# Four-block graph network: the gathered tile's six products at its own place in a step, in place of one run of 24 a group

## What was changed

In an expert pass TensorE no longer skips the first three tiles of a group. It waits for each tile's gather, does the tile's six products at its own place in the step, and counts `tiles_done` up by one at once. The wait for the free PSUM buffer stays at the group's first tile.

```diff
@@ def tile(i, k) of TensorE: after pe.wait_ge(added, ...) at q == 0
-                            burst = width == H
-                            if burst and q < GROUP - 1:
-                                return
-                            for j in range(k - q if burst else k, k + 1):
-                                pe.wait_ge(gathered[j], i * 16 + 16)
-                                hot = onehot[:, g // 2, j % HALF, :]
-                                for a in range(width // D):
-                                    for c in range(PARTS):
-                                        lo = c * width + a * D
-                                        last = tile_sum(sums[:, g % 2, a * WIN:(a + 1) * WIN], ring[:, j, lo:lo + D],
-                                                        hot, j % GROUP == 0 and a == 0 and c == 0, j % GROUP == GROUP - 1)
-                            if q == GROUP - 1:
-                                last.then_inc(tiles_done, GROUP)
+                            pe.wait_ge(gathered[k], i * 16 + 16)
+                            hot = onehot[:, g // 2, k % HALF, :]
+                            for a in range(width // D):
+                                for c in range(PARTS):
+                                    lo = c * width + a * D
+                                    last = tile_sum(sums[:, g % 2, a * WIN:(a + 1) * WIN], ring[:, k, lo:lo + D],
+                                                    hot, q == 0 and a == 0 and c == 0, q == GROUP - 1)
+                            last.then_inc(tiles_done, 1)
```

## What the kernel has to compute

```python
h = x @ W_in + b_in                                   # 6250 x 256
for l in range(3):
    agg = segment_sum(h[src], dst, N) / deg           # gather 106250 rows of 256, sum by target
    logits = concatenate([h, agg]) @ router_W[l] + router_b[l]
    gates  = softmax of the top 2 of 8, zero elsewhere
    weak   = relu(agg @ weak_W[l][e] + weak_b[l][e])                       # 4 experts
    strong = relu(agg @ strong_W1[l][e] + b1) @ strong_W2[l][e] + b2       # 4 experts, 256-512-256
    conf   = sigmoid(h @ conf_W[l] + conf_b[l])
    h = h + conf * sum_e gate_e * expert_e
return h @ W_out + b_out
```

## Baseline

| | us |
|---|---|
| median of 3 runs | 7331.28 (7327.61 to 7331.8) |
| profiled execution, its own time | 7331.52 |
| profiled execution, its span | 7329.8 |
| TensorE busy | 6427.5 (88%) |
| TensorE weight loads | 4784.5 (65%) |
| VectorE busy | 4192.2 (57%) |
| ScalarE busy | 2138.7 (29%) |
| GpSimd busy | 3340.4 (46%) |
| the products of the sums, L788, 14976 | 560.0 |

### Its profile

One profiled execution on the slowest core, in us unless ns is written; L12 is line 12 of the kernel. 1 busy time (PEld: TensorE's weight loads), 2 busy tenths in 40 slices (PEclk: granted clock), 3 DMA queues, 4 the chain that ended last, 5 costly groups with the idle time before them and its releaser, 6 DMA issues. The chain is left out here.

```text
span 7329.8 us, 152713 instructions
## 1 busy us (share of the span) xinstructions
PE 6427.5 (88%) x51092; PEld 4784.5 (65%) x51092; DVE 4192.2 (57%) x11398; ACT 2138.7 (29%) x6589; POOL 3340.4 (46%) x3379
## 2 busy tenths in 40 slices
PE   0688884999999799999799999878888869899899
PEld 0355552788887688888588888656666635555455
DVE  5899994565665466666466666577777722212111
ACT  1444441233332233333244444322222200000000
POOL 0000001777775677777477777377777710000000
PEclk6899997999999899999899999955555579999899
DMA  3343343666665666666566666355555556466564
GB/s 98 91 129 103 120 128 106 200 186 186 187 184 150 190 186 187 184 188 186 153 178 178 178 177 178 111 144 150 150 149 149 148 180 197 148 207 196 174 193 157
DMA packets 708778, 1188.75 MB, mean 162 GB/s; under 512 B 252351, under 2 KB 508387, under 8 KB 705952
## 3 DMA queue, kind: packets, MB, share of 16 engines
q0 software_dynamic: 200640, 601.97, 29.6%
q1 hardware_dynamic: 460576, 447.39, 20.0%
q10 hardware_dynamic: 46784, 129.65, 5.0%
HBM read 990.30 MB, written 188.45 MB: 161 GB/s over the span
## 5 line engine op out<-in xcount | busy, mean ns | idle before, releaser
L625 POOL DMA_INDIRECT ring<-parts,idx x2496 | 2448.4, 981 | 983.4 <-issue 714.3
L2268 PE MATMUL agg_ps<-sheet,big 128*128 128x448 f16 x6174 | 1197.0, 354 | 35.9 <-DMA sheet<-adj 35.9
L1290 PEld LDWEIGHTS hid<-agg,big 128*128 128x128 f32 x9408 | 1113.1, 192 | 51.1 <-issue 36.9
L1290 PE MATMUL hid<-agg,big 128*128 128x128 f32 x9408 | 1133.6, 275 | 0.0
L1251 PE MATMUL y<-big,strong 128*128 128x256 f32 x4704 | 1120.2, 386 | 3.9 <-issue 3.9
L625 POOL DMA_INDIRECT ring<-rows_yh,idx x832 | 840.7, 1011 | 355.0 <-issue 249.0
L2268 PEld LDWEIGHTS agg_ps<-sheet,big 128*128 128x128 bf16 x6174 | 606.2, 99 | 585.0 <-DMA sheet<-adj 38.1
L1251 PEld LDWEIGHTS y<-big,strong 128*128 128x128 f32 x4704 | 859.7, 190 | 103.0 <-issue 4.4
L2078 POOL MEMSET acc<- 128x6400 f32 x4 | 21.7, 5431 | 1971.2 <-POOLq L85 1521.0
L1174 ACT ACTIVATE strong<-hid,s_b 128x128 f32<-128x128 f32 x2352 | 668.6, 367 | 800.6 <-PE hid L1290 798.2
L758 DVE TENSOR_TENSOR acc<-acc,sums 128x128 f32 x624 | 180.4, 289 | 965.2 <-PE sums L788 787.2
(11 more groups left out here) (371 smaller groups left out, 8326.3 us busy)
## 6 DMA issues: line engine op xcount, KB each, us to landing
sheet<-adj SPq DMA_DIRECT2D x294, 784.0 KB, 4.2
ring<-parts,idx POOLq DMA_INDIRECT x2496
adj<-big ACTq DMA_DIRECT2D x7, 5488.0 KB
adj<-acc ACTq DMA_DIRECT2D x7, 5488.0 KB
hp<-parts SPq DMA_DIRECT2D x147, 192.0 KB
relb<-rel_rows ACTq DMA_DIRECT2D x106, 256.0 KB
parts<-cut SPq DMA_DIRECT2D x99, 192.0 KB, 1.8
h<-rows SPq DMA_DIRECT2D x147, 128.0 KB
```

Source lines behind the costliest of these rows:

```text
L625: nc.gpsimd.indirect_dma_start(ring[:, k, 0:YH] if edge_net else ring[:, k, :], None, table, bass.IndirectOffsetOnAxis(ap=idx[:, h, c:c + ...
L1290: ins = nc.tensor.matmul(p["hid"][:, bank_at, j * P:(j + 1) * P], w["s1"][:, k, e, j * P:(j + 1) * P], s["agg"][:, k, :], start=(k == 0), ...
L2268: last = nc.tensor.matmul(ps[:, g % 2, 0:HALF_COLS], now[:, b, c, :], sheet[:, k, s * HALF_COLS:(s + 1) * HALF_COLS], start=(b == 0 and c ...
```

## A guess before measuring

The prediction took TensorE to bound the expert passes. Added turns of 58 to 69 us plus 8 us in the last pass summed to 66 to 77 us; a little less gave 7388 us, range 7335 to 7415.

## Measured

Slower: a run takes 0.67% more time than it did.

| | before | after |
|---|---|---|
| median, 8 runs each | 7330.59 us | 7381.21 us |
| span of the profiled execution | 7329.8 us | 7380.3 us |
| first product of the sums to the first product of the next layer | 3510.5 us | 3566.0 us |
| TensorE busy in that stretch | 3340.9 us | 3399.4 us |

The kernel is slower: the ratio is 1.0067, with a 95% interval of 1.0056 to 1.0078, which is 50.6 us by the medians. The predicted 7388 us lies 7 us above the measured time, and the range of 7335 to 7415 us holds it.

The account below looks back on a forecast made before the run.

Parts of the forecast that it names:

- TensorE sets the pace, so its stream is paid in full: In the three expert passes TensorE is busy 500 of 500 us, so added work is paid in full.
- 0.08 us a turn, from the first fp32 weight load: At each turn from short bf16 products to fp32 expert work, an unhidden first fp32 weight load costs about 0.08 us.
- Five costly turns more a block, the sixth free: In 48 steps of each of three passes, six new turns, one perhaps free: 58 us, up to 69 with it.
- Two more places in the last pass, 8 us on top: In the last pass, two more places of expert work in each of 48 steps add 8 us of turns.
- Most of GpSimd's wait for slots was to go: Over all three passes, most of GpSimd's 79.5 us wait for ring slots goes, and nothing of it reaches the end.
- A little off for the rounded starts: A little is taken off the summed 66 to 77 us, as 0.08 us is a difference of rounded starts.

## Afterwards

### Why the time rose as forecast, and which terms missed

**The main cause.** Each added turn from short bf16 products to fp32 expert work leaves part of the first fp32 weight load open on a saturated TensorE: 0.08 us a turn. Where the kernel before did the 24 short products of four tiles in one run, the kernel after does six at a time between the pieces of expert work, and has about five such turns more in each of 144 blocks. In the expert passes TensorE's busy time rose by 58.5 us and their length by 55.5 us; the median rose by 50.6 us. Two further kernels had one bf16 product of 256 columns added to each tile. With that product between the short products and the fp32 work, instead of ahead of the short ones, the kernel took 105 us less (7532.38 us, not 7637.68 us), and the runs of fp32 products behind it fell from 1.81 to 1.73 us and from 1.87 to 1.79 us. With the products in one run as before, but the semaphore `tiles_done` counted up per tile, the kernel took 7324.15 us beside 7326.18 us, so the counting isn't the cause.

**TensorE sets the pace, so its stream is paid in full: right.** It is busy for 500 of 500 us in both windows away from the pass boundaries, before and after, at a granted clock of 1.00, which is 2.4 GHz, and does fewer products in them.

**0.08 us a turn, from the first fp32 weight load: right.** The prediction took it from two runs of unequal length, 1.81 us for 8 and 3.54 us for 16. The first fp32 product behind the sums shows it by itself. In the kernel after, behind a short product, its weight load and itself are:

```profile
2723.67 0.19 PEld L1285 LDWEIGHTS hid<-agg,big 128*128 128x128 f32 x1
2723.70 0.36 PE L1285 MATMUL hid<-agg,big 128*128 128x128 f32 x1
```

In the kernel with a 256-column bf16 product put between they are:

```profile
2762.44 0.19 PEld L1288 LDWEIGHTS hid<-agg,big 128*128 128x128 f32 x1
2762.55 0.28 PE L1288 MATMUL hid<-agg,big 128*128 128x128 f32 x1
```

Behind the long product the load begins 0.11 us ahead of its product, and the product's record is 0.28 us long. Behind a short one it begins 0.03 us ahead, and the record is 0.36 us long, 0.08 us more. The router's products in the kernel after agree with the size:

```profile
2736.89 0.59 PE L1297 MATMUL misc<-router,ht 128*128 128x9 f32 x4
2737.34 0.59 PE L1297 MATMUL misc<-router,agg 128*128 128x9 f32 x4
```

Four fp32 products of only 9 columns take 0.45 us to the next start, 0.11 us each: they have next to no columns, so that is the pace of the loads. A bf16 product of 64 columns is over in 0.03 us, and 0.11 less 0.03 is 0.08. These rows of the weight loads in the expert passes of the kernel after (number, busy us, mean ns, idle before) show two lengths of fp32 load:

```profile
L1285 PEld LDWEIGHTS hid<-agg,big 128*128 128x128 f32 x9344 | 1090.1, 192 | 1.2 <-issue 1.0
L1246 PEld LDWEIGHTS y<-big,strong 128*128 128x128 f32 x4669 | 842.4, 190 | 93.3 <-issue 2.8
L1336 PEld LDWEIGHTS misc<-ident,row 128*128 128x128 f32 x94 | 9.6, 142 | 1.1 <-DVE lg L1200 1.1
L1346 PEld LDWEIGHTS misc<-ident,hn 128*128 128x128 f32 x47 | 6.6, 141 | 0.0
```

The transposes at L1336 and L1346 load in 142 ns of record, 50 ns less than the others, and their turns cost 0.03 us (0.25 us behind sums, 0.22 behind fp32) instead of 0.08: again 50 ns less. The Trainium skill, page "TensorE: Matmul & The Clock Gate", section "LDWEIGHTS (loading the stationary operand)", gives a load as its columns divided by 1.2, in ns; worked out for 128 columns that is an estimate of 107 ns. The fp32 pace of 0.11 us here agrees; the shorter fp32 loads of the two transposes, also of 128 columns, don't fit it, and there the measurement decides. The same page of the Trainium skill, section "Weight-path perf modes — Fast Weight Load (FWL) and DoubleRow", says that the fast load is used for 128 weights of a type other than fp32; the trace agrees, as pairs of bf16 load and product follow each other in 0.029 us.

**Five costly turns more a block, the sixth free: right.** In the first pass 35 blocks took 14.15 us more, 0.404 us a block; five times 0.08 is 0.40. The turn into the six bf16 products with `hp` is free, as forecast: they take 0.34 us to the next start behind the sums, as they did behind fp32 products, and the 512-column fp32 products behind them take 1.77 us in either kernel. The products' places alone did it: with the products at their own places, but `tiles_done` still counted per group, the blocks took the same 786.74 us.

**Two more places in the last pass, 8 us on top: missed.** The third pass was to lose the most, 19 us as the others and 8 more. From its first block's router products to its 48th's it lost 16.1 us, the other two 20.1 and 22.0. The turns are there: 327 more in this stretch, seven a block as forecast. But 70 of them lead into the two transposes and cost 0.03 us each and not 0.08; with 257 of 0.08 us that makes 23.2 us. And the step took every turn as a pure addition, where the kernel before had hidden waits in that pass: fp32 products needed a copy that ScalarE had just begun, in 30 of 47 blocks, 8.3 us together. With sums in between 1.2 us of it is left. The 23.2 us less these 7.1 us are the 16.1 us measured.

**Most of GpSimd's wait for slots was to go: wrong, and without effect on the time, as forecast.** It rose from 79.5 to 178.4 us, in 358 instead of 102 waits. TensorE paces the ring in either kernel, so GpSimd has to idle somewhere: while the wait for slots grew, its idle time in issuing fell from 714.0 to 636.2 us. That the one turned into the other is read from these sums, not tested. With the products at their own places and the counting per group the wait was 80.6 us at the same loss of time.

**A little off for the rounded starts: right in size, for the wrong reason.** The steps summed to 66 to 77 us, and the forecast took 57 us of it. The rounding wasn't why the sum was too high; the third pass was, by about 10 us. So it is partly luck that the forecast came within 7 us. Of the 55.5 us by which the passes grew in the profiled executions 5.0 us don't reach the end: the parts ahead of the passes were 3.3 us shorter in that execution and those behind them 1.7 us, with the same program there. The first sums begin anywhere from 1258.5 to 1265.9 us in the seven kernels' profiles, so that is the spread of a single execution.

### What to carry to other kernels

On a saturated TensorE, count the places where a run of short, quickly loaded products gives way to one with slow weight loads, and keep them few: group the short products, or, where the group has a long product anyway, let it stand last. To add one for the purpose doesn't pay: that kernel took 7532.38 us, beside 7381.21 us without it. Find the price of a turn by comparing runs of different length from start to start, since busy shares show nothing of it. When work is spread finer, look also for waits on another engine's answer that the spreading covers, as they can lie inside "busy" time.

### What the runs showed of the hardware that was not expected

- TensorE's busy time hides short waits: in the third pass of the kernel before, of a wait of 0.21 us for a copy of ScalarE 0.05 us shows as idle. The distance of starts (2.00 us instead of 1.79) and a gap of 0.22 us on its weight loads show all of it.
- The order of the same products is worth 105 us in 7600: a 256-column bf16 product costs 0.11 us, and where it stands directly ahead of fp32 work 0.08 us of that comes back.
- Three more semaphore increments for each group of four tiles left the time of 35 blocks of the first pass as it was, 772.59 us.
- The fp32 weight loads of the two transposes have a record of 142 ns, those of the other fp32 products 190 ns or more, and behind the short bf16 products they leave 0.03 us open instead of 0.08.
